# A message-passing layer on one core: three of eighty gathered tiles taken as columns on VectorE, two as single rows

## The chip, the cores and the metric

The kernel runs on one core of one Trainium2 chip. The metric is the device time of that core in microseconds (us), from launch to end; less is better. The engines named below are PE (TensorE), DVE (VectorE), ACT (ScalarE), POOL (GpSimd) and SP (SyncE, which here only issues transfers). Each works through its own list of instructions in order; semaphores make one wait for another.

## What is computed

`x` has 12500 nodes of 64 features, and 212500 edges go from `src` to `dst`, sorted by `dst`, each with 64 features of its own. The reference, cut to what matters:

```python
h = jnp.maximum(_layernorm(x, axis=-1), 0.0)
msg_in = jnp.concatenate([h[src], edge_attr_64], axis=1)      # 212500 x 128
msg = jax.nn.relu(msg_in @ W_pre + b_pre)                     # 212500 x 128
z_sum = jax.ops.segment_sum(msg, dst, num_segments=num)       # 12500 x 128
deg = jax.ops.segment_sum(jnp.ones(dst.shape), dst, num_segments=num)
z = z_sum / jnp.maximum(deg, 1.0)[:, None]
u = jax.nn.relu(z @ W_up + b_up) + h
return x + jnp.where(deg[:, None] > 0, u, h)
```

Everything is float32.

## The kernel before

**Chunks and tiles.** Edges are worked on in 415 chunks of 512. A chunk is four tiles (`J = 4`) of 128 edges, one edge per partition: `comb[slot]` holds, per edge, 64 features of its source node (the gathered half) and 64 features of the edge. There are ten slots (`RING`), so a transfer into a slot waits until the chunk that stood there ten chunks earlier has been transposed (semaphore `turned`). The last 20 edges are a tail of their own.

**Stages of a chunk.** PE transposes its four tiles (`turn`, L625) into PSUM; an engine copies the transposes to `comb_t` (`evacuate`, L876 on DVE in the loops; `chunk`, L550 on ACT for the first 15 chunks); PE multiplies by `w_pre` (`multiply`, L631); DVE takes the maximum with minus the bias into `msg` (`message`, L882); PE sums the messages into a window of 64 neighbouring target nodes by a one-hot matrix (`sum_window`, L641). DVE makes that one-hot matrix (`one_hot`, L869), counts its degrees (L892) and adds both windows into `acc` at a position read from `base_ok` into a register (`add_window`, L886 to L897). PE's list has, for chunk n, turn n, multiply n-1, sum n-2. DVE's has one-hot n, evacuate n, message n-1, add window n-2.

**The loops.** Chunks 0 to 14 come first. Then come 20 bodies of 20 chunks (`SC = 20`, 80 tiles): body 0 is written out, bodies 1 to 9 and 10 to 19 are two loops, between which some range checks stand (L967 to L988). Every ten chunks 300 finished nodes are copied out of `acc` (`stage`, L918), projected by `w_up` on PE (`project`) and finished on DVE (`finish`, L922, and `project_done`, L903 to L911). After the loops come the tail, the last 500 nodes and the last stores.

**Who fetches source features.** The normalized table h lies in HBM (`h_table`). POOL gathers one tile per instruction, 128 rows by an index column in SBUF (`gather`, L462). For three of a body's 80 tiles, the fourth tile of the chunks at `ROW_U = (3, 10, 17)`, POOL issues nothing: SP fetches 52 of the 128 rows and ACT 76, one transfer of 256 bytes each (`fetch_rows`, L274), after the byte offsets of up to 28 rows have been read from `row_at` into registers by one instruction (`load_offsets`, L266). SP also issues the edge features of every chunk (L289), the loads of `row_at` and `src_idx`, and the parts and stores of the finished nodes.

Of the kernel before, what the change touches and what calls it, by code (L numbers as in the profile page):

```python
# [5 lines left out]
def gnn_kernel(nc, x, src, dst, edge, W_pre, b_pre, W_up, b_up, out):  # L6
# [3 lines left out]
    N, D = x.shape  # L10
    E, DE = edge.shape
    F = D + DE
    P = 128
# [24 lines left out]
    MIDDLE = BODIES // 2  # L38
    PAIRS = RAW // 2
# [4 lines left out]
    ROW_U = (3, 10, 17)  # L44
    ROW_TILES = len(ROW_U)
    ROW_J = J - 1
    ROW_SP = 52
    ROW_LOAD = 28
    ROW_BY_SP, ROW_BY_ACT = 16 * ROW_SP, 16 * (P - ROW_SP)

    def row_parts(first, past):

        parts = {}
        for r, (u, to) in enumerate(zip(ROW_U, ROW_U[1:] + (ROW_U[0] + SC,))):
# [11 lines left out]
    assert len(SP_PARTS) == SC and all((U + u) % RING not in (U - 1, RING - 1) for u in ROW_U)  # L66
# [16 lines left out]
    EXTRA = (N - LOOP_FIN * FIN) // (2 * NP)  # L83
    G_FIN = N // (2 * NP)
    assert LOOP_FIN * FIN + EXTRA * 2 * NP == N and G_FIN * 2 * NP == N and LOOP_FIN == SB // 2 * BODIES and FS * FP == FIN
# [22 lines left out]
    edge_chunks = edge[0:TAIL0, :].rearrange("(c p j) f -> c p j f", p=P, j=J)  # L108
    row_chunks = src[FIRST * CHUNK:TAIL0].rearrange("(i c e) -> i c e", i=BODIES, c=SC)[:, ROW_U[0]::ROW_U[1] - ROW_U[0], :]
# [4 lines left out]
    row_table = nc.dram_tensor("row_table", [BODIES, ROW_TILES * P], i32)  # L114
    h_bytes = h_table[:, :].rearrange("n f -> (n f)").bitcast(mybir.dt.uint8)
    h_main = h_table[0:MAIN, :].rearrange("(p k) f -> p k f", k=NK)

    with ExitStack() as ctx:
# [3 lines left out]
        def sem(name):  # L122
# [15 lines left out]
        nodes = sb("nodes", [P, NK + 1, D])  # L138
        stats = sb("stats", [P, NK + 1, 6])
# [25 lines left out]
        row_src = sb("row_src", [BODIES, ROW_TILES, CHUNK], i32)  # L165
        row_off = sb("row_off", [BODIES, ROW_TILES, P], i32)
        row_at = [sb(f"row_at{r}", [1, P], i32) for r in range(ROW_TILES)]
        onehot = [sb(f"onehot{k}", [P, J, WIN]) for k in range(U)]
# [10 lines left out]
        tail_onehot = sb("tail_onehot", [TAIL, WIN])  # L179

# [6 lines left out]
        more_sums = [sums, sb("more_sums", [P, 2, FIN])]  # L187
        x_part, h_part, res = ([sb(f"{name}{k}", [NP, FS * D]) for k in range(2)] for name in ("x_part", "h_part", "res"))
        xh, upd = sb("xh", [NP, FS * D]), sb("upd", [NP, FS * D])
        assert EXTRA == 2  # L190
        more_x, more_h, more_xh, more_res = (
            [sb(f"more_{name}{e}", [NP, 2, D]) for e in range(EXTRA)] for name in ("x", "h", "xh", "res"))
# [12 lines left out]
        more_ps = [bank[6], bank[0]]  # L205
# [25 lines left out]
        idx_loads_begun, gathers_begun = sem("idx_loads_begun"), sem("gathers_begun")  # L231
        turned, evacuated, multiplied = sem("turned"), sem("evacuated"), sem("multiplied")
# [29 lines left out]
        def after_loop(e):  # L262
            return LOOP_FIN * FIN + e * 2 * NP
# [248 lines left out]
        def _(act):  # L512
# [67 lines left out]
            with act.Fori(1, BODIES) as i:  # L580
                for r in range(ROW_TILES):
                    fetch_tile(i, r)
# [488 lines left out]
```

## Time and profile before

| | us |
|---|---|
| median of 3 runs | 2037.03 (2035.95 to 2037.93) |
| the profiled execution, its own time | 2036.56 |
| its span in the profile | 2034.8 |
| POOL busy | 1523.9 (75%) |
| PE busy | 1365.5 (67%) |
| DVE busy | 1209.5 (59%) |
| ACT busy | 57.7 (3%) |

Busy time counts an engine's own work. Reading registers, computing addresses, branching and issuing transfers are not counted; in answers on a source line they stand with a q behind the engine's name (DVEq). POOL is busy for 7 tenths of every slice of the profile from the third on; what is left of its time stands as "issue", time in which nothing that the profile shows held it.

### The profile page before, as it was taken

What the parts mean: (1) busy time and instruction counts of PE and PEld (TensorE: products, weight loads), DVE (VectorE), ACT (ScalarE), POOL (GpSimd) and SP (SyncE); (2) the same over time, 40 slices, a digit from 0 to 9 for tenths busy, and PEclk for the clock granted to TensorE, in tenths of its full rate; (3) what the DMA queues carried; (4) which work ended last, traced back from release to release, by engine and by line L of the source; (5) the groups of instructions that cost most, each with busy time, mean ns of one, the idle gap of its engine ahead of it and who ended that gap; (6) DMA issues with size and microseconds to landing.
All of it is one profiled execution on the core that took longest, in us unless ns stands there. A gap on an engine that the chain in (4) does not pass through costs nothing.

```text
span 2034.8 us, 46744 instructions
## 1 busy us (share of the span) xinstructions
PE 1365.5 (67%) x8994; PEld 1318.9 (65%) x8994; DVE 1209.5 (59%) x2992; ACT 57.7 (3%) x107; POOL 1523.9 (75%) x1612
## 2 busy tenths in 40 slices
PE   1876666766676676766657576767767766766676
PEld 0866666666676676666656576667766766666665
DVE  7855555555556565655666565555555656565565
ACT  6500000000000000000000000000000000000000
POOL 7777777777777777777777777777777777777775
PEclk9878888777868777778878877787787778787778
DMA  6422232323222222223223322232323222222321
GB/s 182 96 57 59 59 63 59 62 57 66 62 61 60 61 60 61 59 61 60 60 58 63 62 62 62 59 62 59 67 59 62 60 61 60 62 62 60 62 56 28
DMA packets 381003, 129.78 MB, mean 64 GB/s; under 512 B 353526, under 2 KB 353869, under 8 KB 380601
## 3 DMA queue, kind: packets, MB, share of 16 engines
q1 hardware_dynamic: 320692, 73.29, 17.2%
q0 software_dynamic: 51328, 52.63, 12.2%
q14 instruction: 305, 2.50, 0.4%
q10 hardware_dynamic: 8664, 1.13, 0.3%
q8 instruction: 14, 0.23, 0.1%
HBM read 120.45 MB, written 6.43 MB: 62 GB/s over the span
## 4 chain that ended last, share of the span: by engine, by line
POOL 65%; issue 22%; DMA 6%; PE 4%; DVE 2%; POOLq 1%; ACT 1%; DVEq 0%; SPq 0%; ACTq 0%
POOL comb L462 65%; DMA comb<-h_table,src_idx 6%; PE bank L625 2%; PE bank L631 1%; ACT nodes L527 1%; PE bank L641 1%; DVE stats L760 1%; POOLq L482 1%; POOLq L460 0%; PE bank L649 0%; PE bank L650 0%; DMA nodes<-in_x_dram 0%; DVE nodes L770 0%; DVE e_stats L760 0%; DVE acc L822 0%
## 5 line engine op out<-in xcount | busy, mean ns | idle before, releaser
L462 POOL DMA_INDIRECT comb<-h_table,src_idx x1543 | 1462.8, 948 | 470.9 <-issue 459.0
L625 PE MATMUL bank<-ident,comb 128*128 128x128 f32 x1660 | 335.2, 337 | 609.4 <-DMA comb<-h_table,src_idx 587.6
L625 PEld LDWEIGHTS bank<-ident,comb 128*128 128x128 f32 x1660 | 226.4, 173 | 651.5 <-issue 419.2
L631 PE MATMUL bank<-w_pre,comb_t 128*128 128x128 f32 x3320 | 601.8, 342 | 29.8 <-ACT comb_t L550 26.9
L631 PEld LDWEIGHTS bank<-w_pre,comb_t 128*128 128x128 f32 x3320 | 561.4, 255 | 32.7 <-issue 24.6
L876 DVE COPY comb_t<-bank 128x512 f32<-128x512 f32 x400 | 275.6, 689 | 460.3 <-PE bank L625 455.4
L641 PEld LDWEIGHTS bank<-onehot,msg 128*128 128x128 f32 x3320 | 534.6, 244 | 1.9 <-DVE msg L882 1.8
L641 PE MATMUL bank<-onehot,msg 128*128 128x64 f32 x3320 | 532.5, 317 | 1.4 <-DVE msg L882 1.4
L882 DVE TENSOR_TENSOR msg<-bank,b_neg 128x512 f32<-128x512 f32 x415 | 286.0, 689 | 199.3 <-PE bank L631 194.9
L892 DVE TENSOR_REDUCE deg_win<-onehot 128x64 f32<-128x256 f32 x415 | 244.0, 588 | 51.8 <-issue 12.1
L869 DVE TENSOR_TENSOR onehot<-bank,rel_cols 128x256 f32<-128x256 f32 x415 | 172.9, 417 | 52.5 <-issue 52.5
L895 DVE TENSOR_TENSOR acc<-acc,bank 128x64 f32 x415 | 88.7, 214 | 28.7 <-PE bank L641 26.2
L897 DVE TENSOR_TENSOR acc<-acc,deg_win 128x64 f32 x415 | 94.7, 228 | 4.4
L584 ACT ACTIVATE comb_t<-bank 128x20 f32<-128x20 f32 x1 | 0.2, 188 | 1927.3 <-PE bank L705 1927.3
L649 PE MATMUL bank<-w_up,sums 128*75 128x65 f32 x324 | 52.6, 258 | 2.7 <-ACT sums L555 2.7
L650 PE MATMUL bank<-b_last,sums 128*75 128x65 f32 x324 | 52.0, 256 | 0.0
L462 POOL DMA_INDIRECT comb<-in_x_dram,first_idx x40 | 39.9, 997 | 13.9 <-issue 11.9
L649 PEld LDWEIGHTS bank<-w_up,sums 128*75 128x75 f32 x324 | 41.7, 174 | 2.8 <-issue 2.8
L650 PEld LDWEIGHTS bank<-b_last,sums 128*75 128x75 f32 x324 | 41.4, 173 | 0.0
L462 POOL DMA_INDIRECT comb<-h_table,first_idx x20 | 19.3, 964 | 7.6 <-issue 5.8
L527 ACT ACTIVATE nodes<-nodes,shift,rstd 128x64 f32<-128x64 f32 x68 | 23.0, 425 | 3.3 <-DVE shift L790 3.3
L517 ACT ACTIVATE acc<-zeros 128x2257 f32<-128x2257 f32 (+4 forms) x10 | 22.9, 2304 | 0.0
(101 smaller groups left out, 174.2 us busy)
## 6 DMA issues: line engine op xcount, KB each, us to landing
comb<-h_table ACTq DMA_DIRECT2D x4332, 0.2 KB
comb<-in_edge_attr_dram SPq DMA_DIRECT2D x415, 128.0 KB
comb<-h_table SPq DMA_DIRECT2D x2964, 0.2 KB
comb<-h_table,src_idx POOLq DMA_INDIRECT x1543
x_part<-in_x_dram SPq DMA_DIRECT2D x40, 75.0 KB
h_part<-h_table SPq DMA_DIRECT2D x40, 75.0 KB
out_dram<-res SPq DMA_DIRECT2D x40, 75.0 KB
nodes<-in_x_dram SPq DMA_DIRECT2D x3, 768.0 KB, 10.2
```

What stands on the lines that cost most here:

```text
L462: pool.indirect_dma_start(out=comb[k][:, j, 0:D], out_offset=None, in_=table[:, :], in_offset=bass.IndirectOffsetOnAxis(ap=index[:, j:j + ...
L625: last = pe.transpose(ps_t[k % 2][:, j * P:(j + 1) * P], comb[k][:, j, :], ident[:, :])
L631: last = pe.matmul(ps_m[k % 2][:, j * F:(j + 1) * F], comb_t[k % 2][:, j, :], w_pre[:, :], start=True, stop=True)
L641: last = pe.matmul(ps_w[k % 2][:, 0:WIN], msg[k % 2][:, j, :], onehot[k % U][:, j, :], start=(j == 0), stop=(j == J - 1))
L649: pe.matmul(o, own[:, 0, q, :], w_up[:, :], start=True, stop=False)
L650: last = pe.matmul(o, own[:, 1, q, :], b_last[:, :], start=False, stop=True)
L869: dve.tensor_tensor(onehot[k % U][:, :, :], ps_iota.unsqueeze(1).broadcast_to([P, J, WIN]), rel.unsqueeze(2).broadcast_to([P, J, WIN]), AL ...
L876: dve.tensor_copy(comb_t[k % 2][:, :, :], ps_t[k % 2][:, :].rearrange("p (j e) -> p j e", j=J)).then_inc(evacuated, 1)
L882: dve.tensor_tensor(msg[k % 2][:, :, :], ps_m[k % 2][:, :].rearrange("p (j f) -> p j f", j=J), b_neg[:, :].unsqueeze(1).broadcast_to([P, J ...
L892: dve.tensor_reduce(deg_win[:, :], onehot[k % U][:, :, :].rearrange("p j w -> p w j"), AX.X, ALU.add).then_inc(deg_summed, 1)
L895: dve.tensor_tensor(z, z, ps_w[k % 2][:, 0:WIN], ALU.add).then_inc(added, 1)
L897: dve.tensor_tensor(deg, deg, deg_win[:, :], ALU.add).then_inc(deg_added, 1)
```

## The change

- **Fewer gathers on POOL.** In bodies 1 to 19 POOL leaves out the fourth tile of five chunks per body instead of three: `ROW_U = (10, 18)` by rows and `COL_U = (6, 12, 17)` by columns. It issues 75 gathers per body instead of 77, in 19 bodies.
- **Rows.** Each of the two row tiles has 64 rows from SP and 64 from ACT, in eight parts of 8 rows each, one part per chunk, and ACT's parts stand in its list behind the copy of that chunk's transposes. The list of offsets is read 8 at a time on ACT.
- **Columns.** h is also held in SBUF, in `nodes`. During body 0, PE transposes it pairwise (49 transposes, `turn_nodes`), ACT copies the results back (13 copies), and a node's 64 features then lie in one column of 128 partitions, of which one half is the node's. For a column tile DVE reads the places of the 128 sources into registers, 8 per instruction, and copies 128 columns of one element per partition into `col`, each at an address from a register (`load_places`, `copy_columns`). That is spread over 17 of a body's 20 chunks, with 2 to 4 reads (16 to 32 columns) per chunk. `choose_half` then puts zero where the other node's half is, and `multiply_cols` on PE takes that tile's product in two parts, the edge half from `comb_t` and the column tile against `w_twice`.
- **ACT copies the transposes.** `evacuate` is gone from DVE; ACT's `chunk` does it for all chunks.
- **Order.** PE's list has turn n, sum n-1, multiply n; DVE's has one-hot n, (the staging and finishing of nodes), add window n-1, message n, then the columns.
- **The end.** The tail of 20 edges is done between the two loops, its gather right after the first 15 chunks. The last 500 nodes are projected straight from `acc`, 400 of them before the last chunk's window is summed.
- **Tables.** DVE computes the column places and halves once before body 0 (`columns_of_sources`, 17 small steps on 20 partitions).

```diff
-    ROW_U = (3, 10, 17)
+    ROW_U = (10, 18)
-    ROW_SP = 52
+    ROW_SP = 64
+    ROW_SPAN, ROW_PARTS = 8, 8
+    COL_U = (6, 12, 17)
+    COL_LOADS = ((3, 3, 3, 3, 2, 2), (3, 3, 3, 3, 2, 2), (4, 3, 3, 3, 3))
+    COL_TILES, COL_LOAD = len(COL_U), 8
@@ gpsimd
-                               ROW_J if with_rows and u in ROW_U else J)
+                               ROW_J if with_rows and u in ROW_U + COL_U else J)
@@ scalar
+            def fetch_part(i, r, q):
+                first, past = (ROW_SP + (P - ROW_SP) * k // ROW_PARTS for k in (q, q + 1))
+                if q == 0:
+                    act.wait_ge(row_at_in[r], 16 * i)
+                fetch_rows(act, load_offsets(mybir.EngineType.Activation, r, first, past), r, first, past, rows_by_act[r])
+            def body(i):
+                for u in range(SC):
+                    chunk(SC * i + (FIRST + u), FIRST + u)
+                    if not isinstance(i, int):
+                        for r in range(ROW_TILES):
+                            q = u - (ROW_U[r] - RING + 1)
+                            if 0 <= q < ROW_PARTS:
+                                fetch_part(i, r, q)
@@ tensor
+            def multiply_cols(n, k, c, uses):
+                pe.wait_ge(evacuated, n + 1)
+                for j in range(J - 1):
+                    pe.matmul(ps_m[k % 2][:, j * F:(j + 1) * F], comb_t[k % 2][:, j, :], w_pre[:, :], start=True, stop=True)
+                o = ps_m[k % 2][:, ROW_J * F:J * F]
+                pe.matmul(o, comb_t[k % 2][D:F, ROW_J, :], w_pre[D:F, :], start=True, stop=False)
+                pe.wait_ge(col_h_made[c], uses)
+                pe.matmul(o, col_h[c][:, :], w_twice[:, :], start=False, stop=True).then_inc(multiplied, 1)
@@ vector
+            def load_places(i, u, part):
+                if u not in COL_AT or part >= COL_AT[u][2]:
+                    return []
+                c, first, _ = COL_AT[u]
+                if first == 0 and part == 0:
+                    dve.wait_ge(col_at_in[c], 32 * i)
+                first += COL_LOAD * part
+                places = nc.values_load_multi_w_load_instructions(
+                    col_at[c][0:1, first:first + COL_LOAD], engines=[mybir.EngineType.DVE], ...)[1]
+                return [(c, e, place) for e, place in zip(range(first, first + COL_LOAD), places)]
+            def copy_columns(columns):
+                for c, e, place in columns:
+                    copied = dve.tensor_copy(col[c][:, e:e + 1], node_cols[:, bass.ds(place, 1)])
+            def choose_half(i, c):
+                dve.wait_ge(cols_copied[c], i)
+                dve.scalar_tensor_tensor(out=col_h[c][:, :], in0=col_half[c][:, :], scalar=own_half[:, 0:1], in1=col[c][:, :],
+                                         op0=ALU.is_equal, op1=ALU.mult).then_inc(col_h_made[c], 1)
             def body(i):
                 for u in range(SC):
                     one_hot(n, k)
-                    evacuate(n, k)
-                    if u % (2 * U) == U + 2:
-                        stage(2 * i + u // (2 * U), n - 2)
-                    message(n - 1, k - 1)
-                    add_window(n - 2, k - 2)
-                    if u % (2 * U) == U + 4:
+                    if with_cols and u in COL_U:
+                        choose_half(i, COL_U.index(u))
+                    if u % (2 * U) == U + 3:
                         finish(2 * i + u // (2 * U), u // (2 * U), i + 1)
+                    if u % (2 * U) == U + 1:
+                        stage(2 * i + u // (2 * U), n - 1)
+                    columns = load_places(i, u, 0) if with_cols else []
+                    add_window(n - 1, k - 1)
+                    message(n, k)
+                    for part in range(1, 4 if with_cols else 1):
+                        columns += load_places(i, u, part)
+                    copy_columns(columns)
```

What this does to DVE's list is best seen in the built programs. In them, ISA in front of an operation computes an address in a register, TENSOR_LOAD reads values from SBUF into registers, and REGISTER_ALU is register arithmetic. First DVE in a loop body of before, one chunk:

```order
L869 ISA
L869 TENSOR_TENSOR onehot<-bank,rel_cols 128x256
L874 REGISTER_ALU
L876 COPY comb_t<-bank 128x512
L882 TENSOR_TENSOR msg<-bank,b_neg 128x512
L886 REGISTER_ALU
L886 TENSOR_LOAD base_ok
L886 ISA x2
L892 TENSOR_REDUCE deg_win<-onehot 128x64
L895 ISA
L895 TENSOR_TENSOR acc<-acc,bank 128x64
L897 ISA
```

The same place in the changed program, a chunk with three reads; L1006 is `load_places`, L1013 `copy_columns`, L1038 to L1049 `add_window`, L1034 `message`:

```order
L1027 TENSOR_TENSOR onehot<-bank,rel_cols 128x256
L1006 TENSOR_LOAD col_at
L1038 REGISTER_ALU
L1038 TENSOR_LOAD base_ok
L1038 ISA x2
L1044 TENSOR_REDUCE deg_win<-onehot 128x64
...
L1034 TENSOR_TENSOR msg<-bank,b_neg 128x512
L1006 TENSOR_LOAD col_at x2
L1013 ISA
L1013 COPY col<-nodes 128x1
L1013 ISA
L1013 COPY col<-nodes 128x1
```

The copy of 512 columns has gone, the read of `base_ok` stands behind the one-hot matrix instead of behind the message, and three reads of 8 places and 24 pairs of an address and a one-column copy have come (two pairs are shown).

ACT in the loop body of before, one row tile, between two waits:

```order
L266 TENSOR_LOAD row_at
L274 DMA comb<-h_table 1x256 x28
L266 TENSOR_LOAD row_at
L274 DMA comb<-h_table 1x256 x28
L266 TENSOR_LOAD row_at
L274 DMA comb<-h_table 1x256 x20
```

and in the changed program, one chunk and the start of the next:

```order
L614 ACTIVATE comb_t<-bank 128x512
L311 TENSOR_LOAD row_at
L319 DMA comb<-h_table 1x256 x8
L611 REGISTER_ALU
L614 ACTIVATE comb_t<-bank 128x512
```

The copy of the transposes now stands between short parts of eight rows.

## Rows read from the trace of the kernel before

**Rows 1.** The chain that ended last, shares of the span by engine.

```profile
POOL 65%; issue 22%; DMA 6%; PE 4%; DVE 2%; POOLq 1%; ACT 1%; DVEq 0%; SPq 0%; ACTq 0%
```

**Rows 2.** Costliest groups: line, engine, operation, count | busy us, mean ns | idle before, releaser.

```profile
L462 POOL DMA_INDIRECT comb<-h_table,src_idx x1543 | 1462.8, 948 | 470.9 <-issue 459.0
L625 PE MATMUL bank<-ident,comb 128*128 128x128 f32 x1660 | 335.2, 337 | 609.4 <-DMA comb<-h_table,src_idx 587.6
```

**Rows 3.** Timeline, DVE without waits: start us, length us, engine, line, operation.

```profile
1074.43 0.42 DVE L869 TENSOR_TENSOR onehot<-bank,rel_cols 128x256 f32<-128x256 f32 x1 [0.28 <-issue]
1074.77 0.68 DVE L876 COPY comb_t<-bank 128x512 f32<-128x512 f32 x1
1075.37 0.68 DVE L882 TENSOR_TENSOR msg<-bank,b_neg 128x512 f32<-128x512 f32 x1
1075.97 0.59 DVE L892 TENSOR_REDUCE deg_win<-onehot 128x64 f32<-128x256 f32 x1
...
1076.84 0.42 DVE L869 TENSOR_TENSOR onehot<-bank,rel_cols 128x256 f32<-128x256 f32 x1
```

**Rows 4.** Timeline, a chunk late in its data, PE and DVE.

```profile
1031.89 1.91 PE L631 MATMUL bank<-w_pre,comb_t 128*128 128x128 f32 x8
...
1033.60 1.81 PE L641 MATMUL bank<-onehot,msg 128*128 128x64 f32 x8
1033.84 0.69 DVE L882 TENSOR_TENSOR msg<-bank,b_neg 128x512 f32<-128x512 f32 x1 [1.02 <-PE bank L631]
...
1034.65 0.59 DVE L892 TENSOR_REDUCE deg_win<-onehot 128x64 f32<-128x256 f32 x1
...
1035.54 0.22 DVE L895 TENSOR_TENSOR acc<-acc,bank 128x64 f32 x1 [0.30 <-PE bank L641]
1035.69 0.23 DVE L897 TENSOR_TENSOR acc<-acc,deg_win 128x64 f32 x1
1035.83 0.42 DVE L869 TENSOR_TENSOR onehot<-bank,rel_cols 128x256 f32<-128x256 f32 x1
```

**Rows 5.** Single source lines with their register work: count, duration ns min/median/max.

```profile
L886 DVEq TENSOR_LOAD <-base_ok x415: 299/305/548, 58.3 to 2023.9; - x139
L897 DVEq FUSED_REGOPS  x415: 57/57/77, 60.2 to 2025.3; - x139
L266 ACTq TENSOR_LOAD <-row_at x171: 1528/1909/2234, 154.9 to 1994.3; - x171
```

**Rows 6.** Timeline of operations of one element per partition at the start.

```profile
1.06 0.06 DVE L753 MEMSET w_up<- 128x1 f32 x1
1.06 0.06 DVE L754 MEMSET b_last<- 128x1 f32 x1
```

**Rows 7.** Groups by form: ACT's copy of transposes.

```profile
L550 ACT ACTIVATE comb_t<-bank 128x512 f32<-128x512 f32 x15 | 8.8, 597 | 4.3 <-PE bank L625 4.3
```

**Rows 8.** Timeline, ACT: transfers of single rows issued one behind the other.

```profile
1012.13 3.93 ACTq L274 DMA_DIRECT2D comb<-h_table  x12
```

**Rows 9.** Timeline, DVE: finishing nodes, then the first loop's start.

```profile
187.58 0.41 DVE L922 TENSOR_TENSOR xh<-x_part,h_part 75x256 f32<-75x256 f32 x1
...
189.23 0.41 DVE L869 TENSOR_TENSOR onehot<-bank,rel_cols 128x256 f32<-128x256 f32 x1
```

**Rows 10.** Waits of DVE's first operation of a chunk: us in total, times, longest.

```profile
DVE onehot L869 <- issue: 52.5, 27, 3.4
```

**Rows 11.** Timeline, DVE between the two loops.

```profile
1059.70 0.15 DVE L968 CAST tail_dst_f<-tail_dst 20x2 f32<-20x2 int32 x1
...
1067.01 0.41 DVE L869 TENSOR_TENSOR onehot<-bank,rel_cols 128x256 f32<-128x256 f32 x1
```

**Rows 12.** Timeline, the longest gather of the loops and what stands beside it.

```profile
659.03 0.46 DVE L918 COPY sums<-acc 128x600 f32 x1
659.12 1.20 POOL L462 DMA_INDIRECT comb<-h_table,src_idx  x1 [0.30 <-issue]
```

More of the change, by code:

```diff
@@ L65, in gnn_kernel @@
     SP_PARTS = row_parts(0, ROW_SP)
-    assert len(SP_PARTS) == SC and all((U + u) % RING not in (U - 1, RING - 1) for u in ROW_U)
+    assert len(SP_PARTS) == ROW_SPAN * ROW_TILES and all((U + u) % RING not in (U - 1, RING - 1) for u in ROW_U)
+    COL_U = (6, 12, 17)
+    COL_LOADS = ((3, 3, 3, 3, 2, 2), (3, 3, 3, 3, 2, 2), (4, 3, 3, 3, 3))
+    COL_AHEAD = (0, 3, 8)
+    COL_TILES, COL_LOAD = len(COL_U), 8
+    COL_AT = {}
+    for c, loads in enumerate(COL_LOADS):
+        for q, count in enumerate(loads):
+            COL_AT[len(COL_AT)] = (c, COL_LOAD * sum(loads[:q]), count)
+        assert COL_LOAD * sum(loads) == P and len(COL_AT) <= COL_U[c]
+    assert len({(U + u) % RING for u in ROW_U + COL_U} | {U - 1, RING - 1}) == ROW_TILES + COL_TILES + 2
     NK = N // P
@@ L402, in load_body @@
                         rows_part(i, u)
+                        if u in COL_AHEAD and not first:
+                            load_cols_at(i, COL_AHEAD.index(u))
                     if t == 0 and first:
@@ L579, in _ @@
+            body(0)
             act.wait_ge(h_stored, 16 * (len(PIECES) + 1))
             with act.Fori(1, BODIES) as i:
[L581 to L590 removed]
+                body(i)
@@ L651, in project, with sums_of @@
                 last.then_inc(projected, 1)
+            def sums_of(first, p, s):
+                return acc[:, :, first:first + s * p].rearrange("q c (s p) -> q c s p", s=s)
             for n in range(FIRST):
@@ L673, in body @@
                     uses = SC // RING * i + (k // RING + 1)
-                    rows = [r for r in range(ROW_TILES) if (ROW_U[r] - u) % RING == 0]
-                    if rows and (not isinstance(i, int) or i > 0):
-                        r = rows[0]
-                        tiles = (SC // RING * J - 1) * i + (J * (k // RING + 1) + (0 if u >= ROW_U[r] else 1))
-                        if u == ROW_U[r]:
+                    first = isinstance(i, int) and i == 0
+                    less = [v for v in ROW_U + COL_U if (v - u) % RING == 0]
+                    if less and not first:
+                        tiles = (SC // RING * J - 1) * i + (J * (k // RING + 1) + (0 if u >= less[0] else 1))
+                        if u in ROW_U:
+                            r = ROW_U.index(u)
                             pe.wait_ge(rows_by_sp[r], ROW_BY_SP * i)
@@ new lines, in load_places @@
+            def load_places(i, u, part):
[4 more added lines that the diff above has]
+                    dve.wait_ge(col_at_in[c], 32 * i)
+                    dve.sem_inc(cols_begun, 1)
+                first += COL_LOAD * part
+                places = nc.values_load_multi_w_load_instructions(
+                    col_at[c][0:1, first:first + COL_LOAD], engines=[mybir.EngineType.DVE], min_val=0,
+                    max_val=PAIRS_OF_ROWS * P - 1, skip_runtime_bounds_check_because="the sources are nodes")[1]
+                return [(c, e, place) for e, place in zip(range(first, first + COL_LOAD), places)]
```

281 lines of the change are left out of this document (174 added, 107 removed).

## The prediction

> **What bounds the kernel now.** I read the chain that ended last first, then the costliest groups, then the timeline of one body. The chain lies on POOL for 65% of the span and on "issue" for 22%, which are the gaps between POOL's gathers [rows 1]. One gather takes 948 ns and 470.9 us of idle time fall on 1543 of them, 305 ns each [rows 2], so a tile costs POOL 0.948 + 0.305 = 1.253 us. A body with 77 gathers takes 77 x 1.253 = 96.5 us, 4.8 us per chunk. PE waits for what POOL gathers, 587.6 us in all [rows 2]. DVE is far from its limit: where data lie ready, one chunk follows another on it after 1076.84 - 1074.43 = 2.41 us [rows 3], half of the 4.8. So the question for this change is how much of that half the columns take.
>
> **What POOL gives back.** Two gathers fewer per body are 2.51 us, in 19 bodies 47.6 us. A body of POOL's is then 94.0 us, 4.7 us per chunk. The shorter end (tail done earlier, no copies of the last sums on ACT) gives perhaps 8 us more, of the 20 or so between the last gather and the span's end. If nothing else became late, the time would be 2036.6 - 47.6 - 8 = 1981 us, against the profiled execution's own 2036.56, which is 0.5 below the median and 1.76 above its span.
>
> **What DVE loses.** The copy of the transposes takes 0.60 us of its chunk (1074.77 to 1075.37 [rows 3]). Without it a chunk is 1.81 us. The new order moves one thing: the read of the window's position. It starts when the operation ahead of it has been issued and holds the list for 0.81 us until the degree count (1033.84 to 1034.65 [rows 4]). Before, it was hidden behind the message (0.60 us); now it stands behind the one-hot matrix, which takes only 0.34 us [rows 3], so 0.47 us more are exposed: 2.28 us per chunk without columns. It is made of 0.81 up to the count, 0.51 + 0.36 = 0.87 from the count to the next operation [rows 3], and the message's 0.60.
>
> **What DVE gains: reads.** Each of the 48 reads per body brings 8 values. The trace has reads of one value on DVE, 305 ns, and of 20 or 28 values on ACT, 1528 at least and 1909 in the middle [rows 5]. From one value to twenty that is (1528 - 305) / 19 = 64 ns per value, so eight take 305 + 7 x 64 = 755 ns; with some 40 ns to the next instruction I take 0.80 us. Bounds: 0.34 if eight cost what one does; from above the ACT reads of 20 and 28 values, whose slope of 48 ns leads back to 1528 - 12 x 48 = 0.95, with the gap 1.0. The value taken lies between the nearest rows on either side. Reads run while the operation ahead of them still works, so of two reads behind the message 0.60 us is covered.
>
> **What DVE gains: columns.** Each of the 384 copies per body has an address computed in front of it. The trace shows exactly this pair: the two additions to `acc` and the next one-hot matrix, each with its own address computation, start at 1035.54, 1035.69 and 1035.83 [rows 4], 0.145 us apart, of which the computation itself is 57 ns [rows 5]. The engine isn't what spaces them: operations of one element per partition start within 0.01 us of each other where nothing is computed in between [rows 6]. It is the list itself, computation then operation, that takes the time, and it can't run ahead of itself. A column's address is multiplied and added once, the additions' has a step more. I take 0.13 us per column; from above 0.145; from below 0.057, if the copy were free beside its address. 0.13 is near the upper end since rows 4 are the only pairs of this kind.
>
> By the Trainium skill, "VectorE: DVE Perf Modes", section on the fixed extra latency of SBUF-source ops, a copy from SBUF costs 58 cycles at 0.96 GHz plus its elements, an estimate of 61 ns for one column. By that the columns would take 23 us of a body and not 50; it is the second rival below. By "DMA: Bandwidth & Descriptors", latency section, reading registers has a floor near 600 ns; the trace disagrees with 305 ns [rows 5], so that floor isn't used.
>
> **A body of DVE's.** With r reads a chunk takes 0.81 + 0.87 + 0.80 r + 8 r x 0.13, as the message's 0.60 is covered by reads. That is 5.36 us for two reads (four chunks), 7.20 for three (twelve) and 9.04 for four (one): 21.4 + 86.4 + 9.0 = 116.9 us. Three chunks have no columns. The first follows columns that covered PE's work, 2.28 us. The other two wait for PE, message to message: 0.69 for the message, sum 1.0 to 1.81, product 1.06 to 1.91, and handing over, 2.9 to 4.6 in all (the long ones in [rows 4]); at 3.7 they make 7.4. Finishing nodes costs 189.23 - 187.58 = 1.65 [rows 9] twice, once beside a wait for PE; two copies of sums 0.9; three `choose_half` 0.75; and the start of a loop's turn, where DVE found nothing to do for 52.5 us in 27 cases, up to 3.4 [rows 10], 2.9. The sum is 116.9 + 2.3 + 7.4 + 1.65 + 0.9 + 0.75 + 2.9 = 132.8 us. That is above POOL's 94.0 by 39 us, so DVE's list becomes the bound and POOL, ten chunks ahead at most, waits for `turned`.
>
> **What stays hidden.** ACT per chunk: copy 0.60 [rows 7], read about 0.8 to 1.0, eight rows at 3.93 / 12 = 0.33 [rows 8], 2.6: some 4.3 us. It would be close in 4.7 us and has cover in 5.4 or more. If DVE were fast, ACT's late copies would surface, as PE's transpose n+1 comes soon after product n while ACT still issues rows. SP issues 128 rows instead of 156 and six small loads more, nothing late. PE needs at most 4.8 us per chunk at its slow rate [rows 4] and has 7. The transposed table (49 transposes, 13 copies) and the 17 small steps lie in body 0, where DVE and PE wait for POOL half of the time. Two gathers fewer are worth nothing once POOL waits.
>
> **The sum.** DVE enters the second body at 189.2 [rows 9], and body 0 stays POOL's. Then 19 x 132.8 = 2523; between the loops the checks take 1067.01 - 1059.70 = 7.3 [rows 11], which so far POOL's lead covered, and the tail's steps 1.5; after the last message one sum, one window, one projection and a store, about 8. 189.2 + 2523 + 8.8 + 8 = 2729, with the 1.76 outside the span **2731 us**, a third slower. At the low ends that I find plausible together (0.12 per column, 0.72 per read, short PE chains) a body is 123 and the time 2541; at the high ends (0.145, 1.0, long chains) 150 and 3058.
>
> **Rivals.**
> 1. *POOL stays the bound, faster.* The price is 1981 us. It needs DVE's body below 94.0, so 39 us less: with reads at 0.34 (48 x 0.46 = 22 us less) the columns must cost under 0.085 each, with reads at 0.80 under 0.03. Both lower bounds together (0.34 and 0.057) reach it. For it: DVE idles 41% of the span, and nothing in the trace is a one-column copy or a read of eight. Against it: 384 pairs alone are 50 us of 94, and the work of 20 chunks 46. It decides at the address computation.
> 2. *Cheap columns.* Copies every 0.065 us, the computation's 0.057 [rows 5] and little more, because the copy is handed on while the next address is computed: 25 us less, body 107.8, time 2256. Against it stand the 0.145 of rows 4 with an idle engine.
> 3. *Cheap reads.* Eight values at the price of one: 22 us less, body 110.7, time 2311. Against it stands the growth on ACT between 20 and 28 values.
> 4. *Gathers slowed by the copies.* The longest gather of the loops, 1.20 us against 0.95, began just after a copy within SBUF had started [rows 12]. If every gather lost 0.25, POOL's body would be 75 x 1.50 = 112.5 and the time 205 + 19 x 112.5 + 2 = 2345, even if DVE were quick. By the Trainium skill, "SBUF — State Buffer", section on two separate sides, some copies hold a port pair that GpSimd shares until they end; the row agrees, for a copy of 600 elements. With DVE at 132.8 it would not show.
>
> **Chances.** DVE the bound as costed 0.75, of that 0.05 above 3000; cheap columns 0.07, cheap reads 0.06, slowed gathers 0.02; POOL the bound and faster 0.09; the ends meeting within 0.2% 0.01, 0.2% being about what a measurement of this kernel can tell from no change. Forecast 2731 us. The likeliest case alone spans 2541 to 3058. The range for 8 in 10 takes in rivals 2 to 4 and leaves out the faster case and the top: 2250 to 3000. Faster 0.09, same 0.01, slower 0.90.
>
> **What would show it.** In the profile after: a chain that lies on DVE's list ("issue" on DVE) and not on POOL; POOL's gaps ended by PE's transposes (its wait for `turned`); a period of about 133 us from one loop turn to the next; one-column copies about 0.13 us apart; reads of `col_at` of 0.75 us; PE waiting for `msg`. The forecast is wrong if copies stand closer than 0.1 us, if reads take under 0.5 us, or if POOL is still busy for 7 tenths of each slice.

## The result, and the profile after

| | before | after |
|---|---|---|
| median of the runs | 2037.48 us (2035.95 to 2040.13, 4 runs) | 2576.49 us (2570.03 to 2579.62, 4 runs) |
| span of the profiled execution | 2034.8 us | 2573.0 us |
| TensorE's granted clock, mean | 0.80 | 0.67 |

The ratio is 1.264, with a 95% interval of 1.2624 to 1.2656. The change makes the kernel slower by a quarter. Its direction, and the engine that does it, are those of the forecast; the forecast of 2731 us is 155 us too high.

The chain that ended last, of the kernel after, shares of the span by engine (against [rows 1]):

```profile
DVE 34%; issue 28%; DVEq 23%; PE 13%; POOL 1%; ACT 1%; DMA 0%; SPq 0%; POOLq 0%
```

POOL went from 65% of the chain to 1%. DVE and its list (DVEq, which counts the reads into registers and the computed addresses) hold 57%, and "issue" is here DVE's too. The costliest groups and the waits say the same from the other side. Groups of the page after ("..." stands for groups left out; line, engine, operation, count | busy us, mean ns | idle before, releaser):

```profile
L526 POOL DMA_INDIRECT comb<-h_table,src_idx x1505 | 1427.9, 949 | 988.5 <-PE bank L695 562.1
L728 PE MATMUL bank<-onehot,msg 128*128 128x64 f32 x3320 | 668.6, 368 | 721.0 <-DVE msg L1034 719.5
...
L1013 DVE COPY col<-nodes 128x1 f32 x7296 | 853.0, 154 | 228.3 <-issue 225.5
L701 PE MATMUL bank<-w_pre,comb_t 128*128 128x128 f32 x2864 | 616.2, 384 | 27.5 <-ACT comb_t L614 27.5
...
L614 ACT ACTIVATE comb_t<-bank 128x512 f32<-128x512 f32 x415 | 247.7, 597 | 2186.8 <-PE bank L695 2135.8
...
L695 PE MATMUL bank<-ident,comb 128*128 128x128 f32 x1660 | 380.4, 375 | 25.9 <-DMA comb<-h_table,src_idx 16.0
L1034 DVE TENSOR_TENSOR msg<-bank,b_neg 128x512 f32<-128x512 f32 x415 | 284.4, 685 | 60.1 <-PE bank L701 46.6
...
L1047 DVE TENSOR_TENSOR acc<-acc,bank 128x64 f32 x415 | 88.2, 213 | 47.2 <-PE bank L728 47.1
```

A gather still takes 949 ns, as in [rows 2] (948), although 7296 copies run on DVE beside it: copies of one column don't slow the gathers. POOL's idle time grew from 470.9 to 988.5 us, and 562.1 of it ends with PE's transposes, which is the wait for `turned`. PE's wait for gathered rows fell from 587.6 us [rows 2] to 16.0, and its wait for DVE's messages is 719.5. DVE waits for PE's products only 46.6 us, and for its sums 47.1. So the order of who waits for whom has turned round.

One chunk of DVE's, of the kernel after, three reads and 24 columns (timeline: start us, length us, engine, line, operation, idle before):

```profile
1003.51 0.42 DVE L1027 TENSOR_TENSOR onehot<-bank,rel_cols 128x256 f32<-128x256 f32 x1
1004.97 0.58 DVE L1044 TENSOR_REDUCE deg_win<-onehot 128x64 f32<-128x256 f32 x1 [1.04 <-issue]
1005.47 0.21 DVE L1047 TENSOR_TENSOR acc<-acc,bank 128x64 f32 x1
1005.70 0.23 DVE L1049 TENSOR_TENSOR acc<-acc,deg_win 128x64 f32 x1
1005.85 0.68 DVE L1034 TENSOR_TENSOR msg<-bank,b_neg 128x512 f32<-128x512 f32 x1
1007.19 2.79 DVE L1013 COPY col<-nodes 128x1 f32 x24 [0.66 <-issue]
1009.96 0.43 DVE L1027 TENSOR_TENSOR onehot<-bank,rel_cols 128x256 f32<-128x256 f32 x1
```

The chunk lasts 1009.96 - 1003.51 = 6.45 us where the forecast had 7.20. From the one-hot to the degree count 1.46 us pass, one read and the position's read; from there to the message 0.88; from the message to the first column 1.34, two reads of which the message's 0.60 covers a part; and 24 columns take 2.77 us, 0.115 each. Nothing in it ends with another engine: the chunk is DVE's list and nothing else.

Register work of the kernel after, by line (count, duration ns min/median/max), the rows that answer to [rows 5]:

```profile
L1006 DVEq TENSOR_LOAD <-col_at x912: 591/596/664, 191.3 to 2551.7; - x183
...
L1013 DVEq FUSED_REGOPS  x7296: 46/46/53, 196.7 to 2555.3; - x198
...
L1038 DVEq TENSOR_LOAD <-base_ok x415: 300/316/550, 54.7 to 2564.4; - x139
```

A read of eight values takes 0.596 us and the list goes on after 0.63 in all, not after 0.80. A column's address computation takes 0.046 of its 0.115 us. Turn to turn of the loop a body lasts 124.9 us on the mean in the first loop and 124.0 in the second. The span is then 190.9 + 9 x 124.9 + 9.6 between the loops + 10 x 124.0 + 8.7, or 2573.

### The profile page after: what moved, and what is told of

It is laid out like the page before. It is cut to its first block, busy times and chain, and to the rows that moved or that the text cites. A ratio compares the mean times of both kernels' runs of the same rounds, so it can differ in the third digit from the quotient of the medians.

```text
span 2573.0 us, 58413 instructions
## 1 busy us (share of the span) xinstructions
PE 1746.6 (68%) x9161; PEld 1591.5 (62%) x9161; DVE 1817.8 (71%) x9964; ACT 303.5 (12%) x519; POOL 1488.3 (58%) x1574
## 4 chain that ended last, share of the span: by engine, by line
DVE 34%; issue 28%; DVEq 23%; PE 13%; POOL 1%; ACT 1%; DMA 0%; SPq 0%; POOLq 0%
DVE col L1013 19%; DVEq L1006 15%; DVEq L1038 7%; PE bank L728 5%; DVE onehot L1027 4%; DVE msg L1034 3%; PE bank L701 3%; DVE acc L1047 2%; PE bank L709 2%; POOL comb L526 1%; DVE deg_win L1044 1%; DVE acc L1049 1%; PE bank L713 1%; PE bank L711 1%; ACT nodes L591 1%
## 5 line engine op out<-in xcount | busy, mean ns | idle before, releaser
L526 POOL DMA_INDIRECT comb<-h_table,src_idx x1505 | 1427.9, 949 | 988.5 <-PE bank L695 562.1
L728 PE MATMUL bank<-onehot,msg 128*128 128x64 f32 x3320 | 668.6, 368 | 721.0 <-DVE msg L1034 719.5
L728 PEld LDWEIGHTS bank<-onehot,msg 128*128 128x128 f32 x3320 | 608.5, 274 | 841.9 <-DVE msg L1034 775.7
L1013 DVE COPY col<-nodes 128x1 f32 x7296 | 853.0, 154 | 228.3 <-issue 225.5
L701 PE MATMUL bank<-w_pre,comb_t 128*128 128x128 f32 x2864 | 616.2, 384 | 27.5 <-ACT comb_t L614 27.5
L701 PEld LDWEIGHTS bank<-w_pre,comb_t 128*128 128x128 f32 x2864 | 549.8, 285 | 28.4 <-issue 25.6
L614 ACT ACTIVATE comb_t<-bank 128x512 f32<-128x512 f32 x415 | 247.7, 597 | 2186.8 <-PE bank L695 2135.8
L695 PE MATMUL bank<-ident,comb 128*128 128x128 f32 x1660 | 380.4, 375 | 25.9 <-DMA comb<-h_table,src_idx 16.0
L1034 DVE TENSOR_TENSOR msg<-bank,b_neg 128x512 f32<-128x512 f32 x415 | 284.4, 685 | 60.1 <-PE bank L701 46.6
L695 PEld LDWEIGHTS bank<-ident,comb 128*128 128x128 f32 x1660 | 307.8, 204 | 28.9 <-issue 18.5
L1047 DVE TENSOR_TENSOR acc<-acc,bank 128x64 f32 x415 | 88.2, 213 | 47.2 <-PE bank L728 47.1
L1049 DVE TENSOR_TENSOR acc<-acc,deg_win 128x64 f32 x415 | 94.3, 227 | 7.1
L709 PE MATMUL bank<-w_pre,comb_t 128*128 128x128 f32 x342 | 78.7, 392 | 0.0
L709 PEld LDWEIGHTS bank<-w_pre,comb_t 128*128 128x128 f32 x342 | 69.0, 292 | 0.0
L713 PE MATMUL bank<-w_twice,col_h 128*128 128x128 f32 x114 | 40.7, 455 | 17.5 <-DVE col_h L1019 17.1
```

Of the source, the lines that this page charges most:

```text
L526: pool.indirect_dma_start(out=comb[k][:, j, 0:D], out_offset=None, in_=table[:, :], in_offset=bass.IndirectOffsetOnAxis(ap=index[:, j:j + ...
L614: act.activation(comb_t[k % 2][:, :, :], ps_t[k % 2][:, :].rearrange("p (j e) -> p j e", j=J), ACT.Copy).then_inc(evacuated, 1)
L695: last = pe.transpose(ps_t[k % 2][:, j * P:(j + 1) * P], comb[k][:, j, :], ident[:, :])
L701: last = pe.matmul(ps_m[k % 2][:, j * F:(j + 1) * F], comb_t[k % 2][:, j, :], w_pre[:, :], start=True, stop=True)
L709: pe.matmul(ps_m[k % 2][:, j * F:(j + 1) * F], comb_t[k % 2][:, j, :], w_pre[:, :], start=True, stop=True)
L728: last = pe.matmul(ps_w[k % 2][:, 0:WIN], msg[k % 2][:, j, :], onehot[k % U][:, j, :], start=(j == 0), stop=(j == J - 1))
```

## The experiments

All are changes to the kernel after. The first seven ran once each; repeated runs of the kernel after lie within 10 us of each other, which is little beside what these were to tell apart. A table further down has their bodies side by side.

**1. Columns from a fixed place.** The copies stay, 384 in a body, but read a fixed column.

```diff
-                    copied = dve.tensor_copy(col[c][:, e:e + 1], node_cols[:, bass.ds(place, 1)])
+                    copied = dve.tensor_copy(col[c][:, e:e + 1], node_cols[:, e:e + 1])
```

> The changed kernel, with every one-column copy reading a column fixed in the program, so that no address is computed in front of it; the 48 reads per body and the 384 copies stay. The columns copied are therefore the wrong ones. Theory (the list of instructions spaces the copies: address, copy, address, copy, 0.115 us per pair in the changed kernel's trace): without the address a copy every 0.03 to 0.065 us, 19 to 33 us less per body, time 1990 to 2215 us, with about 2175 if the copies stand 0.06 apart. Rival A (the engine itself needs 0.115 us per one-column copy, or waits for GpSimd's port each time): the spacing stays 0.115 us and the time 2576 us.

Measured: 1986.22 us, 4 below the low end of what was expected. The edit took more away than the addresses: no read of `col_at` is left on DVE's list, as nothing used the registers any more. What it shows is the copies alone. Timeline of that run:

```profile
1004.60 2.02 DVE L1013 COPY col<-nodes 128x1 f32<-128x1 f32 x32
1006.53 0.41 DVE L1027 TENSOR_TENSOR onehot<-bank,rel_cols 128x256 f32<-128x256 f32 x1
```

32 copies take 1.93 us of the engine, 0.060 each. With them alone POOL is the bound again (66% of the chain), a body takes 94.2 us. So it is not the copying that makes the kernel after slow, but what is computed and read for it. By the Trainium skill, "VectorE: DVE Perf Modes", section on the fixed extra latency of SBUF-source ops, a copy of one column is an estimate of 61 ns. The trace agrees with it as the spacing of the copies, 0.060 us, and not as the length of one: the record of a single copy lasts 144 ns in this run and 154 in the kernel after, and such records overlap. It prices the engine, and the kernel after is paced by the list.

**2. A chunk's registers read once.** Only the first read of a chunk with columns is left, and its eight values serve all the chunk's columns.

```diff
-                places = nc.values_load_multi_w_load_instructions(
...
+                if part == 0:
+                    read[:] = nc.values_load_multi_w_load_instructions(
...
+                places = read
```

> The changed kernel, with one read of eight places per chunk whose registers serve all of the chunk's copies: 17 reads per body in place of 48, all 384 copies with their addresses stay, and most columns are the wrong ones. Theory (a read holds VectorE's list for 0.63 us, and of the two behind the message 0.60 us is hidden): the 31 reads less give 31 x 0.63 = 19.5 us per body at most, 9.3 us (16 times 0.60 less) if the message's time comes into the open instead; 124.9 falls to 105 to 116, time 2205 to 2400 us. Rival B (reads run ahead beside the engine's work and cost nothing): 2576 us.

Measured: 1985.42 us. The expectation missed, and the trace tells that the edit was not the one intended: beside the reads (323 of 912 are left) the address computations fell too, to 2584 of 7296, since columns with the same register share an address. POOL holds 52% of this run's chain, DVE and its list still 10%. Experiments 1 and 2 together say that reads and addresses are the cost, and don't say which of the two.

**3. Every second column.** The reads stay, 192 of 384 columns are copied.

```diff
-                for c, e, place in columns:
+                for c, e, place in columns[1::2]:
```

> The changed kernel, with only every second column copied (192 address and copy pairs per body instead of 384) and the reads as they are; the other columns stay zero. Theory (each pair costs 0.115 to 0.12 us of VectorE's list, and VectorE's list is the bound throughout): 192 x 0.118 = 22.7 us less per body, 19 bodies 430 us, time 2146 us. Rival C (something else in the body, PE's chain or ScalarE's copies between rows, is nearly as late as VectorE): less than half of that, above 2360 us.

Measured: 2140.82 us, within 6 us of what was expected. A body is some 102 us instead of 124.4, so 192 columns with their addresses cost 22.7 us, 0.118 each. All 912 reads stand in this trace.

**4. No columns.** Neither reads nor copies; the column tiles stay zero, so that the messages of the three tiles lack the source node's half.

```diff
-                first += COL_LOAD * part
+                return []
...
-                dve.wait_ge(cols_copied[c], i)
```

> The changed kernel without the reads and the copies of columns; the column tiles stay zero, and GpSimd still issues 75 gathers per body, ScalarE still copies the transposes and fetches its rows, PE still makes the product in two parts. Theory (the columns on VectorE are all that is late): GpSimd is the bound again at 75 x 1.253 = 94.0 us per body, time 1975 to 1990 us. Rival D (ScalarE's rows between its copies, or PE's new order, cost something of their own): above 2010 us.

Measured: 1983.85 us, as expected. That is the case of the first rival, POOL as the bound, with the columns free of charge: 75 gathers and a body of 94 us. It was priced at 1981.

**5. One address for eight columns.** All 48 reads stay and all 384 copies, but the eight columns of a read share its first value.

```diff
-                return [(c, e, place) for e, place in zip(range(first, first + COL_LOAD), places)]
+                return [(c, e, places[0]) for e in range(first, first + COL_LOAD)]
```

> The changed kernel with its 48 reads of eight places, in which the eight copies behind a read all use the first place, whose address is computed once: 48 address computations per body instead of 384, all 384 copies stay; most columns are the wrong ones. The run with fixed columns dropped the reads as well as the addresses, and the run with one read per chunk shared its addresses too, so that neither told them apart; this one keeps the reads. In those two runs copies without an address stood 0.060 us apart. Theory (the pair of address and copy takes 0.115 us of the list, the copy alone 0.060): 336 x 0.055 = 18.5 us less per body, and 1 to 2 us fewer refills of the list, 124.9 to about 105; time 2160 to 2225 us. Rival (the reads are what is late, the addresses are hidden): above 2500 us. Rival (the addresses are all of it): at GpSimd's bound, 1985 us.

Measured: 2061.03 us, 100 us below the low end of what was expected. Timeline of that run, a chunk with 24 columns:

```profile
1087.15 0.42 DVE L1027 TENSOR_TENSOR onehot<-bank,rel_cols 128x256 f32<-128x256 f32 x1
1088.16 0.58 DVE L1044 TENSOR_REDUCE deg_win<-onehot 128x64 f32<-128x256 f32 x1 [0.59 <-DVE onehot L1027]
...
1089.04 0.68 DVE L1034 TENSOR_TENSOR msg<-bank,b_neg 128x512 f32<-128x512 f32 x1
1090.39 1.54 DVE L1013 COPY col<-nodes 128x1 f32 x24 [0.67 <-issue]
1091.85 0.41 DVE L1027 TENSOR_TENSOR onehot<-bank,rel_cols 128x256 f32<-128x256 f32 x1
```

Such a chunk takes 4.70 us instead of 6.45 (1087.15 to 1091.85), so 21 addresses less are 1.75 us, 0.083 each. 1.31 us of it lie in the copies: 24 take 1.46 us now, 0.061 each, where they took 2.77. The other 0.44 lie behind the one-hot matrix, where the degree count comes after 1.01 us instead of 1.46: the list is done with the copies before the engine is, and the read that stands next in it begins 0.44 us before the one-hot matrix starts. The body says nearly the same, 26.8 us less for 336 addresses, 0.080 each. So of the 0.115 us of a column some 0.083 are its address on the list and 0.03 the hand-over of the copy itself; the engine's 0.060 lies beside that. The expected time had only 0.055 us per address, the difference between a column in the kernel after (0.115) and a copy alone (0.060). It missed because it left out that the list runs ahead while the engine still copies.

**6. One wide read for a chunk.** Behind the message one read brings all 16, 24 or 32 values of a chunk.

```diff
-                    columns = load_places(i, u, 0) if with_cols else []
                     add_window(n - 1, k - 1)
                     message(n, k)
-                    for part in range(1, 4 if with_cols else 1):
-                        columns += load_places(i, u, part)
-                    copy_columns(columns)
+                    copy_columns(load_places(i, u) if with_cols else [])
```

> The changed kernel with one read per chunk of 16, 24 or 32 places, behind the message, in place of two to four reads of eight; every address and copy stays. Theory (a read costs about 0.26 us plus 0.042 us per value, from 0.305 for one value and 0.596 for eight, and 0.60 us is hidden by the message): a chunk of 24 columns falls from 6.45 to about 5.8 us, one of 16 from 4.9 to 4.5; about 10 us less per body, time 2360 to 2400 us. Rival (a read costs the same per value however many it brings, 0.075 us): 24 values take 1.8 us, chunks fall by 0.1 us at most, time above 2520 us.

Measured: 2489.38 us, between what theory and rival expected. The reads of that run (ns min/median/max):

```profile
L1005 DVEq TENSOR_LOAD <-col_at x323: 1098/1608/2114, 195.0 to 2467.8; - x162
```

16, 24 and 32 values take 1.098, 1.608 and 2.114 us, and eight take 0.596: a straight line, 63 ns per value and some 0.09 us for the read itself. A read's price is the number of its values. The wide read saves two starts of about 0.12 us in a chunk of 24, and the chunk falls from 6.45 to 6.21 us. I had expected a fixed price per read, from the 305 ns that one value takes, and there is little of it. By the Trainium skill, "DMA: Bandwidth & Descriptors", latency section, reading registers has a floor near 600 ns; eight values took 596 ns here, but one took 316 (L1038 above) and 32 took 2114, so the trace disagrees with a floor and shows a price per value.

**7. Two tiles by columns.** 76 gathers and 256 columns in a body.

```diff
-    COL_U = (6, 12, 17)
-    COL_LOADS = ((3, 3, 3, 3, 2, 2), (3, 3, 3, 3, 2, 2), (4, 3, 3, 3, 3))
-    COL_AHEAD = (0, 3, 8)
+    COL_U = (6, 12)
+    COL_LOADS = ((3, 3, 3, 3, 2, 2), (3, 3, 3, 3, 2, 2))
+    COL_AHEAD = (0, 3)
```

> The changed kernel with two column tiles per body in place of three (76 gathers per body on GpSimd). Theory: VectorE loses 16 reads and 128 pairs, 16 x 0.63 + 128 x 0.12 = 25.4 us less some 3 us of messages that come into the open, so a body of 99 to 103 us, still above GpSimd's 95.2: time 2085 to 2160 us. Rival (VectorE is late only through the last of three tiles, by its four reads): at GpSimd's bound, 2005 us.

Measured: 2233.12 us, slower than expected. A body is 106.5 us, 18 less than with three tiles where the reads and columns taken away are 16 x 0.63 + 128 x 0.115 = 24.8. The chunks with columns last as long as before (6.45 and 4.92 us), so the difference lies in the chunks from which they went: chunks 12 to 16 took 35.7 us together and now take 17.3, where 35.7 - 24.8 = 10.9 would be left. Five messages that no read covers any more account for 5 x 0.60 = 3.0 of the 6.4 between. For the rest, a timeline of that run, chunks 14 and 15:

```profile
812.69 0.60 ACT L614 ACTIVATE comb_t<-bank 128x512 f32<-128x512 f32 x1 [3.66 <-PE bank L695]
...
813.51 2.79 ACTq L319 DMA_DIRECT2D comb<-h_table  x8
...
814.78 0.60 PE L695 MATMUL bank<-ident,comb 128*128 128x128 f32 x4
...
816.47 0.60 ACT L614 ACTIVATE comb_t<-bank 128x512 f32<-128x512 f32 x1 [3.18 <-issue]
...
817.12 1.16 PE L701 MATMUL bank<-w_pre,comb_t 128*128 128x128 f32 x8 [0.29 <-ACT comb_t L614]
...
818.32 0.69 DVE L1034 TENSOR_TENSOR msg<-bank,b_neg 128x512 f32<-128x512 f32 x1 [0.97 <-PE bank L701]
```

ACT copies the transposes of a chunk and issues eight rows (2.79 us) before it looks at the next transposes. PE has them ready at 815.38, the copy begins at 816.47, and PE's product and DVE's message wait behind it. ACT's copies then stand 3.78 us apart, more than the 2.3 us that a chunk without columns takes of DVE's list. ACTq is in the chain with 7%, where it had none. This is the cost that the prediction called covered. It comes up only where chunks follow each other faster than that: in experiment 4, where POOL brings one every 4.7 us, the same rows cost nothing. That the rows are the whole of the rest is read from the trace; no run moved them.

**8. One tile by columns, at chunk 17.**

```diff
-    COL_U = (6, 12, 17)
+    COL_U = (17,)
-    COL_LOADS = ((3, 3, 3, 3, 2, 2), (3, 3, 3, 3, 2, 2), (4, 3, 3, 3, 3))
+    COL_LOADS = ((1,) * 16,)
-    COL_AHEAD = (0, 3, 8)
+    COL_AHEAD = (0,)
```

> The changed kernel with one column tile per body, one read and eight columns in each of 16 chunks, and two row tiles: 77 gathers per body as before the change. Theory (VectorE's body is then about 80 us, GpSimd's 96.5 the bound, and only the shorter end is gained): 2025 to 2032 us against 2037. Rival (the new order and ScalarE's copies between rows cost something where GpSimd is the bound): 2040 us or more.

Measured over three rounds: 2084.05 us (2077.28 to 2085.94), ratio 1.0234, interval 1.0211 to 1.0257. The expectation missed. Waits of that run (us in total, times, longest us):

```profile
PE bank L695 <- DMA comb<-h_table: 377.8, 21, 21.1
DVE xh L1074 <- DMA h_part<-h_table: 306.0, 18, 17.2
```

The place where they arise, a stretch of SyncE's queue in the timeline of that run:

```profile
952.78 2.61 SPq L319 DMA_DIRECT2D comb<-h_table  x8
969.46 0.23 SPq L430 DMA_DIRECT2D col_at<-col_table  x1
969.78 0.37 SPq L431 DMA_DIRECT2D col_half<-half_table  x1
```

SyncE does nothing from 955.4 to 969.46 and then asks for the next body's columns. It waits there for the column tile of the body before, which is made at chunk 17, while SyncE is some nine chunks ahead of DVE and stands at chunk 0 of the next body. Rows and parts of `h` queued behind it come late; DVE's chunk 18 lasts 25.4 us, each other one 3 to 6. The last body, which asks for nothing more, takes 78.4 us. The numbers in my edit were at fault, not the columns.

**9. One tile by columns, at chunk 12, asked for at chunk 3.**

```diff
-    COL_U = (6, 12, 17)
+    COL_U = (12,)
-    COL_LOADS = ((3, 3, 3, 3, 2, 2), (3, 3, 3, 3, 2, 2), (4, 3, 3, 3, 3))
+    COL_LOADS = ((2, 1, 1) * 4,)
-    COL_AHEAD = (0, 3, 8)
+    COL_AHEAD = (3,)
```

> One tile by columns (chunk 12) and two by rows, so GpSimd has 77 gathers in a body, as in the kernel before. Unlike the run with its one column tile at chunk 17, SyncE asks for the next body's indices only at chunk 3, when the tile of the body before has been made for long: SyncE is some 9 chunks ahead of VectorE, so there it looks at what VectorE does at chunk 14, past 12. Theory (the 2084 us of that run came from SyncE's wait for the finished column tile, 9 chunks too early, and VectorE's list with one column tile is far from being the bound): reads and copies are 16 x 0.63 + 128 x 0.115 = 24.8 us in a body instead of 74.4, VectorE's list some 74 us, GpSimd sets the pace with 77 gathers: between the run without columns (1984 us, 75 gathers) plus 19 x 2 x 1.2 = 2029 us and the kernel before, so 2022 to 2040 us, no chunk over 8 us. Rival (even one column tile costs VectorE or ScalarE's three-microsecond parts so much locally that TensorE is late): 2065 to 2095 us, with the time lost evenly over the chunks that hold copies. One look at its chunk 18 tells: 25 us there if SyncE still comes late, under 6 if not.

Measured: 2030.60 us (2028.53 to 2032.96, 7 runs), beside 2035.30 for the kernel before (10 runs): ratio 0.9976, interval 0.9965 to 0.9987. As expected, and chunk 18 lasts about 4 us. The chain of that run, by engine:

```profile
POOL 69%; issue 23%; DMA 2%; PE 2%; DVE 2%; POOLq 1%; ACT 1%; SPq 0%; DVEq 0%; ACTq 0%
```

The eight columns of one of its chunks, in the timeline:

```profile
1002.75 0.68 DVE L1034 TENSOR_TENSOR msg<-bank,b_neg 128x512 f32<-128x512 f32 x1
1003.35 0.57 DVE L1013 COPY col<-nodes 128x1 f32 x8
1003.83 0.41 DVE L1027 TENSOR_TENSOR onehot<-bank,rel_cols 128x256 f32<-128x256 f32 x1
```

Eight columns take 0.48 us, 0.060 each: their addresses were computed while the message ran, so with one read in a chunk even the list's part is hidden. It is the fastest of the versions that compute everything, by a quarter of one per cent. GpSimd has the same 77 gathers as in the kernel before; which part of the change brings the 4.7 us was not taken apart.

**10. Three tiles by rows and one by columns.** 76 gathers. The edit is that of experiment 9 with the column tile at 13, its reads spread over 13 chunks and asked for at chunk 4, and

```diff
-    ROW_U = (10, 18)
+    ROW_U = (12, 15, 18)
-    ROW_SPAN, ROW_PARTS = 8, 8
+    ROW_SPAN, ROW_PARTS = 3, 8
```

> One tile by columns (chunk 13) and three by rows (chunks 12, 15, 18), half of whose rows ScalarE fetches: 76 gathers in a body. Theory (GpSimd sets the pace as long as no list is fuller): one gather less than the run with 77, 19 x 1.2 = 23 us less, 2000 to 2015 us, faster than the kernel before by 1 to 1.7%. Rival (a third tile by rows makes a list the bound: ScalarE has 24 parts of 8 rows and 3.4 us, crowded into chunks 3 to 17, so up to 2 or 3 parts in a chunk of 4.7 us, and TensorE waits for the transposes' copies behind them; SyncE fetches 64 rows of a tile in three chunks, 21 rows of 0.25 us and their reads each): a body of 100 to 110 us, 2090 to 2290 us, with ScalarE's or SyncE's list in the chain of waits.

Measured over three rounds: 2426.99 us, ratio 1.1924, interval 1.1904 to 1.1944. The rival's mechanism, and more than it had given. Chain of that run:

```profile
SPq 39%; issue 20%; ACTq 17%; PE 8%; DVE 5%; POOL 4%; ACT 3%; DVEq 2%; DMA 2%; POOLq 0%
```

SyncE's list alone holds 39%: it issues 64 rows of a tile within three chunks, and its reads of their places take 1.5 to 1.9 us each. This narrow spacing was the one I found for three row tiles beside a column tile in the ring's ten slots; a version with the rows spread out was not tried.

## Why the prediction was right, and where it missed

**The bound.** POOL's 1.253 us per tile and its 94.0 us for 75 gathers hold: experiments 1, 2 and 4, whose chains lie on POOL for 66, 52 and 63%, have bodies of 94 us and times of 1984 to 1986 us, where the first rival had 1981. That DVE's list becomes the bound, POOL waits for `turned` and PE for messages is what the chain and the groups after show. Experiments 3 to 5 show it by taking parts of the list away.

**The sizes.** The body came out at 132.8 us and is 124.4 (the mean of both loops). Term by term:

| term of the sum | predicted | measured | body, us |
|---|---|---|---|
| 48 reads of eight values | 0.80 us | 0.63 us | -8.2 |
| 384 columns with addresses | 0.13 us | 0.115 us | -5.8 |
| one-hot to count, without reads | 0.81 us | 0.83 us | +0.3 |
| count to message | 0.87 us | 0.88 us | +0.2 |
| three chunks without columns and the loop's turn (measured 12.7, less 0.3 for a `choose_half`) | 12.6 us | 12.4 us | -0.2 |
| left over | | | +5.3 |

The term of the reads is the one that was mis-sized most. The slope of 64 ns per value, from ACT's reads of twenty, was right on DVE too (63 in experiment 6), but I started it at the 305 ns of a single value. Eight values lie on the line of 0.09 + 0.063 each, and a single value lies above it. The column's 0.13 was near, but one reading under it was not right: that the engine doesn't space such operations. [rows 6] are fills, 0.01 us apart; copies from SBUF with no address between them start 0.060 us apart (experiment 1). It did not change the sum, as the list takes 0.115. The fourth rival's rule, gathers slowed by copies within SBUF, is refuted for copies of one column: 949 ns after, 948 before, also in experiment 9 where POOL is the bound.

The left-over is in part seen. Within runs of copies the list stops now and then. Timeline of the kernel after:

```profile
1000.39 0.73 DVE L1013 COPY col<-nodes 128x1 f32 x6 [0.66 <-issue]
1001.43 2.10 DVE L1013 COPY col<-nodes 128x1 f32 x18 [0.31 <-issue]
```

Six columns take 1.04 us there, where six times 0.115 are 0.69: a hole of 0.35 us. Such chunks last 6.81 instead of 6.45, or 5.27 instead of 4.92. Counted over the trace, there are 114 such holes among the copies, six in each of 19 bodies and nearly always at the same six places, and within a body they stand 127 to 129 of DVE's recorded instructions apart, register work included. So they seem to go by the number of instructions, and six are 2.1 us of the 5.3. What the list does in that time no row tells. The first column begins 0.08 us after the last read behind the message has ended its 0.63, in 17 chunks 1.4 us. A chunk with the finishing of nodes, 8.62, costs 2.17 more than one without (predicted 1.65), 0.5 us. Some 1.3 us stay open.

**The ends.** First loop from 190.9 (predicted 189.2), 9.6 between the loops (8.8), 8.7 at the end (8): 3.2 us of the 2576.

The result against the forecast is thus 19 x (132.8 - 124.4) = 160 us less, and 3 more at the ends. The range that was given holds the result, the likeliest case's own (2541 to 3058) too; with the body of 123 us that it names, the low end of the latter is 2545. Of the rivals, cheap columns and cheap reads each had the direction of the miss and not its size: the columns would have had to come every 0.065 us and came every 0.115, the reads at 0.34 and took 0.63.

**What each version's body holds**, with DVE's or POOL's list as the bound:

| version | reads | addresses | columns | body, us | time, us |
|---|---|---|---|---|---|
| after | 48 | 384 | 384 | 124.4 | 2576 |
| one wide read per chunk | 17, same values | 384 | 384 | 120.1 | 2489 |
| every second column | 48 | 192 | 192 | 102 | 2141 |
| one address for eight | 48 | 48 | 384 | 97.6 | 2061 |
| copies only | 0 | 0 | 384 | 94.2 | 1986 |
| no columns | 0 | 0 | 0 | 94 | 1984 |

## What to carry to other kernels

An engine that idles 41% of the time has no room for work that costs its instruction list more than its datapath: price an indexed copy by the register read and the address in front of it (0.08 us each per column here, against 0.060 for the copy), and ask how much of that the engine's longer operations cover. Eight columns behind a message were nearly free; 24 made the list the bound. And when work is moved to queues that run ahead, look where their waits stand: a request asked for nine chunks too early stopped SyncE for 14 us in every body, and rows queued in front of ScalarE's copies cost nothing until chunks followed each other faster than ScalarE's 3.8 us.

## What the runs showed of the hardware that I had not expected

- Registers read on VectorE cost 63 ns per value (0.596, 1.098, 1.608 and 2.114 us for 8, 16, 24 and 32), and a single value 0.30 to 0.32.
- The list and the engine overlap more than the 0.145 us pairs of [rows 4] let one think: a computed address held the list for 0.083 us and a copy for about 0.03, and where a longer operation ran ahead of them the copies came every 0.060 us.
- Holes of 0.35 us in long runs of short instructions, one in every 127 to 129 instructions of DVE's, with "issue" as their only name.
- PE was granted a lower clock where it waited for messages. A stretch of 400 us of the kernel after (busy us and count by engine in the order PE, PEld, DVE, ACT, POOL; granted clock, DMA share, GB/s):

```profile
200.00:600.00 400.00, 278.56 (x1385) 254.03 (x1385) 283.73 (x1602) 38.22 (x64) 257.83 (x273) 0.63 0.26 51
```

The same stretch of the kernel before:

```profile
200.00:600.00 400.00, 273.62 (x1793) 264.48 (x1792) 232.52 (x547) 0.00 (x0) 302.44 (x320) 0.79 0.29 61
```

The mean granted clock fell from 0.79 to 0.63 of full speed, which is more time at the lower of its two levels (1.2 and 2.4 GHz), while PE did fewer matmuls in the same time. It decided little here, since PE waited 719.5 us for DVE's messages and DVE only 93.7 for PE's products and sums; no run took its part alone.
